# Perceiver kernel on one core: keys ahead of queries at the start, five staged weight tiles ahead of a 2 MB transfer

**Trace summary.** How to read it: one execution, slowest core, us unless ns; L and a number is a source line. 1 busy time by engine, 2 the same in 40 slices (tenths; PEclk the granted TensorE clock), 3 DMA queues, 4 the chain that set the end, 5 groups by cost and what they waited for, 6 DMA issues and landing times.

```text
span 494.6 us, 7397 instructions
## 1 busy us (share of the span) xinstructions
PE 441.7 (89%) x2856; PEld 331.2 (67%) x2856; DVE 233.4 (47%) x496; ACT 175.3 (35%) x517; POOL 78.9 (16%) x89
## 2 busy tenths in 40 slices
PE   6999999999999799999991039999999999999984
PEld 5596894795796676799990016577656866865652
DVE  4213232233133442899999962133542443643555
ACT  3312412322322434557672002136436326343020
POOL 4311011011012002214032001030133004000001
PEclk9999999999999899999997558999999999999998
DMA  8953302900930983045306000595646513040000
GB/s 302 365 204 114 142 1 85 342 2 1 313 112 5 340 250 119 3 122 154 125 6 235 14 2 0 172 357 195 234 121 225 188 52 119 2 170 1 0 1 11
DMA packets 40290, 64.37 MB, mean 130 GB/s; under 512 B 2398, under 2 KB 20990, under 8 KB 40256
## 3 DMA queue, kind: packets, MB, share of 16 engines
q1 hardware_dynamic: 39776, 63.64, 37.4%
q10 hardware_dynamic: 224, 0.23, 0.2%
q0 software_dynamic: 256, 0.04, 0.0%
HBM read 63.77 MB, written 0.13 MB: 129 GB/s over the span
## 4 chain that ended last, share of the span: by engine, by line
PE 67%; DVE 22%; DMA 4%; ACT 2%; issue 2%; SPq 1%; POOL 1%; POOLq 0%; DVEq 0%
PE bankA L520 28%; PE bankTO L697 6%; PE bankW L714 6%; DVE work L1428 5%; PE bankA L500 5%; DVE work L1414 5%; PE bankS L668 5%; PE bankTO L677 3%; DMA wq_sb<-in_L_attn_w_gate 2%; DMA wq_sb<-in_L_xattn_Wq 2%; DVE small L1416 2%; PE bankW L800 2%; PE bankA L614 2%; PE bankA L565 1%; PE bankTO L701 1%
## 5 line engine op out<-in xcount | busy, mean ns | idle before, releaser
L520 PE MATMUL bankA<-wv_hi,ctx_hi 128*128 128x256 f32 x256 | 74.7, 292 | 0.0
L520 PE MATMUL bankA<-wv_hi,ctx_lo 128*128 128x256 f32 x256 | 72.4, 283 | 0.0
L520 PE MATMUL bankA<-wv_lo,ctx_hi 128*128 128x256 f32 x256 | 72.4, 283 | 0.0
L520 PEld LDWEIGHTS bankA<-wv_hi,ctx_hi 128*128 128x128 f32 x256 | 49.0, 192 | 3.1 <-issue 2.6
L520 PEld LDWEIGHTS bankA<-wv_lo,ctx_hi 128*128 128x128 f32 x256 | 49.1, 192 | 0.6 <-issue 0.5
L520 PEld LDWEIGHTS bankA<-wv_hi,ctx_lo 128*128 128x128 f32 x256 | 49.0, 192 | 0.0
L946 ACT ACTIVATE knat<-bankA 128x128 f32<-128x128 f32 x64 | 16.9, 288 | 66.6 <-PE bankA L520 66.6
L1202 DVE COPY kv<-bankA 128x512 f32<-128x512 f32 (+1 forms) x22 | 14.8, 678 | 50.7 <-PE bankA L520 45.6
L520 PE MATMUL bankA<-wk_hi,ctx_hi 128*128 128x256 f32 x128 | 37.1, 290 | 0.0
L697 PE MATMUL bankTO<-work,kv 128*128 128x128 f32 x256 | 35.7, 283 | 1.0 <-ACT work L1018 0.8
L520 PE MATMUL bankA<-wk_lo,ctx_hi 128*128 128x256 f32 x128 | 36.2, 283 | 0.0
(11 more groups left out here) (229 smaller groups left out, 868.0 us busy)
## 6 DMA issues: line engine op xcount, KB each, us to landing
wo_sb<-in_L_xattn_Wo SPq DMA_DIRECT2D x8, 2048.0 KB, 9.0
wq_sb<-in_L_xattn_Wq SPq DMA_DIRECT2D x7, 2048.0 KB, 8.8
wk_in<-in_L_xattn_Wk SPq DMA_DIRECT2D x8, 512.0 KB, 7.3
wv_in<-in_L_xattn_Wv SPq DMA_DIRECT2D x8, 512.0 KB, 8.2
wq_sb<-in_L_ffn_w SPq DMA_DIRECT2D x12, 256.0 KB, 3.6
wq_sb<-in_L_attn_w_gate SPq DMA_DIRECT2D x10, 256.0 KB, 5.4
wq_sb<-in_L_attn_w_up SPq DMA_DIRECT2D x10, 256.0 KB, 6.1
wq_sb<-in_L_attn_w_down SPq DMA_DIRECT2D x10, 256.0 KB, 4.1
```

Of the source, the lines that this page charges most:

```text
L520: mm = pe.matmul(dst, st(a, k), mv(b, k), start=(k == 0 and n == 0), stop=(k == KT - 1 and n == 2))
```

**Timings so far.**

| what | value |
|---|---|
| median of 3 runs | 497.44 us (494.01, 497.44, 497.69) |
| span of the profiled execution | 494.6 us |
| PE busy | 441.7 us (89%) |
| DVE, ACT, POOL busy | 233.4, 175.3, 78.9 us |
| DMA | 64.37 MB, mean 130 GB/s |
| granted TensorE clock, mean | 0.958 |

**Computes.**

```
def reference(x, ctx_4096, ...weights...):
    x = x + xattn0(layernorm(x), ctx_4096)   # 32 heads, 8 key/value heads of 128, biases; Wq 512x4096, Wkv 512x2048, Wo 4096x512
    x = x + attn0(layernorm(x))              # silu gate (1376), the smaller half of each row by magnitude set to 0, times up, then down
    x = x + ffn0(layernorm(x))               # silu(x1) * x2, with biases
    x = x + xattn1(layernorm(x), ctx_4096)   # keys also from the latents, RMS norm of queries and keys
    x = x + attn1(layernorm(x))              # causal, rotary, 32 heads of 16
    x = x + ffn1(layernorm(x))               # ternary weights, quantised x, gelu
    return x
```

**Modification.** At the start, w_k is loaded first, then the context, w_v and w_q. TensorE turns six context tiles and x, computes the first tile of keys (it needs only context tiles 0 to 3), turns the last two context tiles, computes the other keys, one tile of values, the queries, a second tile of values, turns the queries, and computes the last two tiles of values. Five matmuls on dummy data, `keep_clock(5)`, and the wait ahead of them are gone; ScalarE and VectorE take their work in the order that goes with it, and the mean and variance of x come ahead of the context tiles on VectorE. In the last pair of heads of the first cross-attention, the issue of staged tiles 8 to 12 (three gate and two up tiles) moves ahead of the 2 MB of output weights. The arithmetic is the same.

```diff
--- before.py
+++ after.py
@@ -94,9 +94,9 @@
 
 
 
-    order = [("ctx", t) for t in range(6)] + [("x", 0), ("ctx", 6), ("ctx", 7), ("Q", 0, 0), ("rows",)]
-    order += [("K", 0, 0, 0), ("QT", 0, 0)] + [("K", 0, 0, i) for i in range(1, 4)]
-    order += [("V", 0, 0, i) for i in range(4)]
+    order = [("ctx", t) for t in range(6)] + [("x", 0), ("rows",), ("K", 0, 0, 0), ("ctx", 6), ("ctx", 7)]
+    order += [("K", 0, 0, i) for i in (2, 1, 3)] + [("V", 0, 0, 0), ("Q", 0, 0), ("V", 0, 0, 1), ("QT", 0, 0)]
+    order += [("V", 0, 0, i) for i in (2, 3)]
 
     def spread(fill, counts):
 
@@ -397,13 +397,13 @@
                     dst, src = dst[0:r, :], w[t * P:t * P + r, :]
                 sp.dma_start(dst, src).then_inc(d_st[i % STG], 16)
 
+            load_kv((0, 0), "k")
             for t, d in enumerate(d_ctx):
                 r = (t % 4) * P
                 sp.dma_start(ctx_in[:, t, :], ctx_4096[t // 4, r:r + P, :]).then_inc(d, 16)
-            load_kv((0, 0), "k")
+            load_kv((0, 0), "v")
             for k, d in enumerate(d_wq0):
                 sp.dma_start(wq_sb[:, k, :], WQ[0][k * P:(k + 1) * P, 0:8 * HD]).then_inc(d, 16)
-            load_kv((0, 0), "v")
             load_wo(0, 0)
             load_kv((0, 1))
             load_wq(0, 1)
@@ -416,8 +416,10 @@
                 load_stage(n)
             load_wo(0, 2)
             load_kv((1, 0))
+            for n in stage_order[STG:STG + 5]:
+                load_stage(n)
             load_wo(0, 3)
-            for n in stage_order[STG:2 * IT + STG]:
+            for n in stage_order[STG + 5:2 * IT + STG]:
                 load_stage(n)
             load_kv((1, 1))
             for n in stage_order[2 * IT + STG:3 * IT + STG]:
@@ -479,10 +481,7 @@
             def turn_norm(layer):
                 for name in fills.get(f"x{layer}", []):
                     general(name)
-                if layer == 0:
-                    pe.wait_ge(ctx_hi_done, S // P)
-                    keep_clock(5)
-                elif layer == 4:
+                if layer == 4:
                     keep_clock(14)
                 pe.wait_ge(xn_done, layer + 1)
                 turn_x(("x", layer))
@@ -529,9 +528,9 @@
                 j, b = i // 2, i % 2
                 if i == 0:
                     split_ready(0, p, 0)
-                if p == 0 and i == 0:
-                    emptied(pe, ("ctx", 6))
-                    emptied(pe, ("ctx", 7))
+                if p == 0 and i < 2:
+                    for t in range(4 * b, 4 * b + 4):
+                        emptied(pe, ("ctx", t))
                 a = take(("K", 0, p, i))
                 thrice(a[:, :], lambda n, k: (wk_hi, wk_lo)[n][:, k, j * HD:(j + 1) * HD],
                        lambda n, k: ctx_of(n, k, slice(b * S, (b + 1) * S))).then_inc(a_full, 1)
@@ -750,17 +749,19 @@
             for t in range(6):
                 ctx_tile(t)
             turn_norm(0)
-            for t in range(6, 8):
-                ctx_tile(t)
-            queries(0, 0)
             pe.wait_ge(d_rows, 128)
             a = take(("rows",))
             pe.transpose(a[:, 0:50], rows[0:50, :], ident[0:50, 0:50]).then_inc(a_full, 1)
             keys0(0, 0)
+            for t in range(6, 8):
+                ctx_tile(t)
+            for i in (2, 1, 3):
+                keys0(0, i)
+            by_token(("V", 0, 0, 0), (wv_hi, wv_lo), 1)
+            queries(0, 0)
+            by_token(("V", 0, 0, 1), (wv_hi, wv_lo), 1)
             turn_queries(0, 0)
-            for i in range(1, 4):
-                keys0(0, i)
-            for i in range(4):
+            for i in (2, 3):
                 by_token(("V", 0, 0, i), (wv_hi, wv_lo), 1)
             for p in range(NP):
                 cross(0, p)
@@ -1044,15 +1045,22 @@
 
             act.dma_start(csts[:, :].bitcast(U32), cst).then_inc(d_cst, 16)
             act.dma_start(xres[:, :], x.rearrange("b l d -> (b l) d")).then_inc(d_x, 16)
-            for t in range(8):
+            def context_hi(t):
                 full(act, ("ctx", t))
                 act.activation(ctx_hi[:, :, t * P:(t + 1) * P], bank(("ctx", t))[:, :]
                                .rearrange("p (k n) -> p k n", k=KT), ACT.Copy).then_inc(ctx_hi_done, 1)
+
+            context_hi(0)
             split_hi(0, 0, "K")
+            for t in range(1, 6):
+                context_hi(t)
+            split_hi(0, 0, "V")
+            general(("K", 0, 0, 0))
+            for t in range(6, 8):
+                context_hi(t)
+            for i in (2, 1, 3):
+                general(("K", 0, 0, i))
             general(("Q", 0, 0))
-            split_hi(0, 0, "V")
-            for i in range(4):
-                general(("K", 0, 0, i))
             for p in range(NP):
                 split_hi(*splits[p + 1])
                 cross(0, p)
@@ -1369,27 +1377,32 @@
                 outputs(layer, p, 3)
                 f(5)
 
-            for t in range(8):
+            def context_lo(t):
                 name = ("ctx", t)
                 dve.wait_ge(ctx_hi_done, t + 1)
                 full(dve, name)
                 c = slice(t * P, (t + 1) * P)
                 dve.tensor_tensor(ctx_lo[:, :, c], bank(name)[:, :].rearrange("p (k n) -> p k n", k=KT),
                                   ctx_hi[:, :, c].bitcast(F32), ALU.subtract).then_inc(empties(name), 1)
+
+            dve.wait_ge(d_x, 16)
+            stats()
+            for t in range(6):
+                context_lo(t)
                 if t == 2:
-                    dve.wait_ge(d_x, 16)
-                    stats()
-                elif t == 4:
                     normalise(0)
-                elif t == 5:
-                    turned_x(0)
+            turned_x(0)
             copy(("rows",), colw[:, 0:50], bank(("rows",))[:, 0:50])
+            for t in range(6, 8):
+                context_lo(t)
             emptied(dve, ("rows",))
             link(dve.tensor_scalar(bqs[:, :], colw[:, 0:NH], SCALE, None, ALU.mult))
             link(dve.scalar_tensor_tensor(out=qkw[:, :], in0=colw[:, 48:49], scalar=SCALE, in1=colw[:, 49:50],
                                           op0=ALU.mult, op1=ALU.mult))
+            for i in range(2):
+                general(("V", 0, 0, i))
             general(("QT", 0, 0))
-            for i in range(4):
+            for i in range(2, 4):
                 general(("V", 0, 0, i))
             for p in range(NP):
                 cross(0, p)
```

**Predicted.** TensorE was taken to bound both places, so holes in its stream count; 0.8 us gained in the opening and 1.4 us in the last pair sum to 2.2 us, giving 495.2 us, expected between 491.3 and 498.3.

**Effect.** The kernel now needs 0.84% more time.

The changed kernel takes 500.76 us (median of 4 runs, 499.39 to 500.94), the kernel before 496.08 us beside it (4 runs, 494.01 to 497.69): the ratio is 1.0084, 95% interval 1.0057 to 1.0112. It is slower by 0.84%, about 4.2 us. The traced execution spans 497.6 us, against 494.6 us before.

A forecast was written before the change was run, and what follows sets the result against it.

The forecast's parts named there:

- a gain of 0.8 us in the opening: Opening of the first cross-attention: 12.2 + 4.7 = 16.9 us against 17.6, about 0.8 us gained.
- 1.4 us in the last pair: Last head pair of the first cross-attention: gain remaining after about half of some 3 us is given back.
- the time would stay within 1%: Whole kernel: time within 1% of before, chance 0.81; faster by over 1% 0.14, slower by over 1% 0.05.
- the start of the keys: Opening: first keys start at about 12 us instead of 17.60, once the bank of the sixth context tile is drained.
- the sixth context tile turned 1.4 us later: Opening: with the context behind 0.5 MB of w_k, TensorE turns its sixth tile at about 11 us.
- What moves behind the keys: Opening: 1.09 us of context tiles and 3.58 us of queries now stand behind the keys, 4.7 us in the sum.
- the second 2 MB of w_q: After the opening: issued only after the queries, near 31 us, landing near 40, just ahead of their use.
- a fall of the clock as the keys begin: Opening, strongest way to a slower kernel: lower clock stretches some 4 us of work to 8, time 499 us.
- the wait at the first tile behind the 2 MB: Last pair: tile 13, wanted since 170.6 us, lands near 173 because the output weights are issued near 163.
- the wait at the ninth gate tile: Last pair: 2.03 us there and a little at the tenth, about 3 us together, goes with tiles 8 to 12 ahead.
- gave back about half of the 3 us: Last pair: the late landing of tile 13 returns about half of the gain, leaving 1.4 us.

**Why the prediction was wrong.**

**The cause of the outcome.** The change loses in both places, and the losses add. With the new opening alone the kernel took 1.9 us more than before (ratio 1.0038, 1.0018 to 1.0058), with the five tiles ahead alone 1.6 us more (1.0033, 1.0018 to 1.0049), and with both 4.2 and 4.4 us more in two measurements (1.0084 and 1.0088). In the opening, the first tile of context lands some 2 us later or more behind w_k, and the keys start 7.3 us after it; in the last pair, the first tile behind the 2 MB of output weights lands after TensorE wants it, and TensorE then works at half its clock. The forecast was 495.2 us, a gain of 0.8 us in the opening (12.2 + 4.7 against 17.6 makes 0.7) and 1.4 us in the last pair; both signs were wrong. That the time would stay within 1% held, as slower by 0.84%.

**The opening: the step that failed is the start of the keys.** The forecast had the sixth context tile turned 1.4 us later than before, at about 11 us, and the keys 1.2 us behind it, at 12.2 us. In the trace of the changed kernel the sixth tile was done at 7.56 + 4.18 = 11.74 us, and the keys came 1.75 us behind it, at 13.49 us: both terms were too small. What moves behind the keys, two context tiles and the queries, was sized rightly: from the start of the keys to the first scores it takes 23.2 us before and 28.0 us after, 4.75 us more, where 4.7 was forecast. So the change gains only if the keys start before 17.60 - 4.75 = 12.85 us. They started at 13.49 us in that trace, and at 13.9 to 14.8 us in four other traces with this opening. The first scores came 0.64, 1.74, 1.80, 1.94 and 2.52 us after the 40.81 us of before. The forecast that the second 2 MB of w_q would land just ahead of their use held: they were issued at 32.23 us, landed 7.3 us later, and the queries that use them ran at 43.17 us without a wait.

Two things set the start of the keys. One is the first context tile, which TensorE turns at 4.00 us before and at 6.16 to 7.47 us after, behind w_k in the queue. The other is a chain of fixed length. In all six traces with this opening, from the first turned context tile to the first matmul of keys, it is 7.33 to 7.34 us: 13.49 - 6.16, 14.59 - 7.25, 14.81 - 7.47 and so on. In that stretch ScalarE rounds the first tile, splits w_k (1.05 us) and rounds the second; VectorE starts the low part of that second tile 3.18 to 3.19 us after the first tile in all six, and then makes the other low parts and normalises x; and each bank that TensorE wants is one that VectorE has still to drain. The forecast followed TensorE and the landing of the last tile; the chain that counts ran through the engines that empty the banks, from the landing of the first. This is read from the traces; no run shortened that chain. With only 128 KB of w_k ahead, the tile and the keys both came 0.50 us sooner than with all of it on the same chip, in one trace each, so the late landing carries through, but the bytes of w_k are the smaller part of the two microseconds. What the rest is stays open.

**The clock in the opening.** The forecast named a fall of the clock as the keys begin as the way to a slower kernel, at 499 us. It is real, but not the rule, and smaller than the 4 us forecast for it: in two of the six traces with this opening the granted clock stood at 0.50 for about three microseconds there, and the first twelve matmuls of keys took 4.4 to 4.5 us instead of 3.0. In the two traces with the old opening, which keeps its dummy matmuls, the clock stayed at 1.00. Whether putting the dummies back would cure it was not tried.

**The last pair: the term that was mis-sized is the wait at the first tile behind the 2 MB, and the clock behind that wait was left out.** That tile is tile 13, counted from 0; the forecast was right that the wait at the ninth gate tile (tile 8) would go and come back at it. The gain was also sized rightly: counted from the first gate tile, tile 11 is turned 171.44 - 159.96 = 11.48 us on, where before it was 173.85 - 159.31 = 14.54, so 3.06 us sooner, and 3 was forecast. But from there to the end of the pair it takes 18.73 us instead of 12.35, 6.4 us more, of which 3.42 us are the wait at tile 13 and up to 2.6 us the low clock behind it. The forecast gave back about half of the 3 us. Its own figures, tile 13 wanted at 170.6 us and landing at 173, make a wait of 2.4 us, so that 0.6 us and not 1.4 would have remained; and the clock had no term.

Tile 13 landed at 175.85 us. The 2 MB could be issued only after tiles 11 and 12 had their slots, at 164.05 us and not 163; and tile 13 took 11.33 us from issue to landing (11.0 to 12.3 in the other traces with the 2 MB ahead of it), where some 9 to 10 had been assumed, as the 9.91 us of before for the tenth gate tile. The transfers were no slower for that: from issue to landing they ran at 328 GB/s for tile 13, and at 323 GB/s for the tenth gate tile before, so by an estimate from these figures 0.5 MB more were moved until tile 13 had landed. With the 2 MB cut to 256 KB, and everything issued as late as in the changed kernel, the wait was gone and the kernel took 495.39 us, 1.09% or 5.4 us less than the changed kernel: the bytes ahead in the queue are the cause, and the late slots alone hold nothing up. The Trainium skill ("DMA: Bandwidth & Descriptors", section "Queues, rings and completion order") states that on each DMA engine the descriptors of a ring are consumed in their order. The trace agrees, with the wait of 3.42 us that went when those bytes went.

The second half is the clock. After the longer wait TensorE worked at 0.50 for six microseconds, against three before. With dummy matmuls in the wait the clock stayed at 1.00, tile 13 landed no sooner, and the rest of the pair took 11.63 us, against 14.27 us in the changed kernel and 13.0 to 14.0 us in the other traces with the wait; the kernel took 1.4 us less than the changed kernel by their ratios to the kernel before, though the intervals overlap. The Trainium skill warns of this ("TensorE: Matmul & The Clock Gate", section "HAM oscillation — how this bites in real kernels"): a wait for a transfer between bursts of matmuls can drop the clock, so that the next burst starts slow. The trace agrees, with 0.50 from 176 to 180 us.

Together the last pair of heads took 26.9 and 28.0 us with the old order of the tiles, and 30.2, 30.1, 28.6 and 30.9 us with the new one and nothing else altered in that pair. The waits were 2.03 and 3.01 us at the ninth gate tile with the old order, and 3.04 to 4.35 us at tile 13 with the new one.

**What stays open.** Single executions differ by some microseconds; one part of that is where the clock rises again. In the traces of the kernel before and of the changed kernel the down projection behind the search, which starts at the low clock, took 8.31 us before and 7.28 us after, which hides 1 us of the loss. How late the first context tile lands differs too: 7.25 to 7.47 us in three traces from one chip, 6.16 and 6.56 us in two others with all of w_k ahead. And the gain of 2 us with little of w_k ahead is larger than the 0.5 us by which its keys came sooner.

**What to carry to other kernels.**

A transfer that is moved ahead in a queue sends one behind it to the place where it stood: before moving it, follow the first item behind the large transfer, with its issue time, the bytes ahead of it, and the time when it is wanted. A wait of TensorE is to be priced with the low clock behind it, which here cost 1.4 to 2.6 us behind waits of 3.0 to 4.4 us. And where a start is to be pulled forward, sum the chain of the engines that empty the buffers, from the first landing on, and set it against the work that moves behind.

**What the runs showed of the hardware.**

- What stands first in the queue at the start can cost more than its bytes account for. The first context tile was turned at 4.00 us with the context first (where TensorE waited for the constants, so it had landed by then), at 6.06 us with 128 KB of w_k ahead of it, and at 6.16 to 7.47 us with 512 KB ahead; on the one chip that had both of the last two, the difference was 0.50 us. Why is open.
- The clock can fall without one long wait just ahead. In the opening of one trace TensorE was busy for 0.30 and 0.47 us in two windows of 1 us, with no single idle stretch of more than 0.72 us by the timeline's rows from 8 to 14 us, and the clock went from 1.00 over 0.84 to 0.50. In the first trace of the same kernel, with 0.53 and 0.64 us busy, it stayed at 1.00. The busy time of two such windows does not settle it: with 0.46 and 0.64 us the clock fell in the trace with little of w_k ahead, and with 0.46 and 0.62 us it stayed in the trace with dummies in the later wait.
- Dummy matmuls held the clock through a wait for a transfer: 3.47 us of them, followed by 0.93 us of idle time, and the granted clock read 1.00 throughout, where it had fallen to 0.50 behind the same wait without them.
